# A first attention whose scores are computed a second time turned, with four heads stacked by a round trip through DRAM

## The chip, the cores and the metric

One core of a Trainium2 chip runs the kernel. The metric is the device time of one execution in microseconds, the median over the runs. Engines: TensorE (PE; PEld is its weight load), VectorE (DVE), ScalarE (ACT), GpSimd (POOL), SyncE (SP), and 16 DMA engines. Matrix products land in PSUM, eight banks of 128 partitions by 512 fp32 columns.

## The reference

Two layers on a sequence x of 16 batches by 128 tokens by 128 features. Each layer is a cross attention to a context of the same shape and a feed-forward part with experts:

```python
x = x + xattn0(layernorm(x), ctx)     # 16 heads of 8, with biases
x = x + ffn0(layernorm(x))            # shared expert + 8 experts, top 2 gates, exact gelu
x = x + xattn1(layernorm(x), ctx)     # 16 heads of 64
x = x + ffn1(layernorm(x))            # 8 experts, top 2, silu(gate) * up
```

The change touches `xattn0` alone:

```python
qh, kh, vh = split(q @ Wq.T + bq), split(k @ Wk.T + bk), split(v @ Wv.T + bv)   # 16 heads of 8
attn = softmax(qh @ kh.T * 8 ** -0.5)
out  = merge(attn @ vh) @ Wo.T + bo
```

## The kernel before

The program has four stages in a row: first attention, experts (`Experts`, X0: 9 experts, the shared one included, each 16 jobs of 512 tokens), second attention, sparse experts. Each engine runs an instruction stream of its own, written out by hand; a Python loop over units emits it, and semaphores order the engines. What stands at which unit is fixed by small tables (`OWN_STEPS`, `NEXT_STEPS`, `CONTEXT_STEPS`, `side_jobs`).

A *unit* of the attention is one batch (128 queries, 128 keys) by four heads (a *quad*). A *block* is the four batches of a *group* (512 tokens) with one quad, so four units; a group is four blocks, 16 units; there are four groups, 64 units. `n` is the unit number, `u` that inside its group.

For one group, `qk_job` projects context and normalized input to keys and queries (fp32, 128 features by 512 tokens). `head_keys` multiplies the keys by a mask per head, so that one fp32 matmul per unit gives the scores of four heads side by side (128 queries by 4 x 128 keys) without moving data between partitions: half of the masks run on VectorE (L1020), half on GpSimd (L938). Then, per unit:

- `score` (L770): the fp32 matmul into bank 0 or 1, four units ahead of the rest (`AHEAD`);
- `row_max` (VectorE, L984): negated maximum per query and head;
- `exps` (ScalarE, L882): four exponentials of 128 columns, each with its own bias and its sum read from the accumulator;
- `invert` (VectorE, L991) and the product with the inverse sums on GpSimd (L952);
- `turn` (L784): four fp32 transposes of the normalized weights, then a copy out of PSUM, by ScalarE (L890) and VectorE (L996) in turn;
- `weigh` (L804): per head a matmul of values (32 columns) and turned weights, into four 32-partition parts of one bank;
- per block, `out_copy` (VectorE, L1007); per group, four output projections of four matmuls each (L749) and their addition to x (L1046).

Between the units stand the norms of the next group and of the experts' input (`norm_stats` L305, `norm_power` on GpSimd L317, `norm_scale` L322, `norm_turn` L335, `norm_copy` L341, `norm_split` L346 and L348), the split of the context for the second attention (L353, L355), and on GpSimd the split of the first experts' weights (L1206, L1209).

SP issues all loads at the start, then the second expert's weights and, behind them, one large DMA that blanks the table `slots` (L1765), which the sparse experts need much later. The experts' first two hidden matmuls (`hidden`, `three`: L678 to L680, fp32r) are put among the last units of the attention.

## Time and profile before

| | |
|---|---|
| median of 3 runs | 826.18 us (823.63 to 826.93) |
| profiled execution | 822.52 us |
| its span, first to last instruction | 820.7 us |
| mean granted TensorE clock | 0.962 |
| TensorE busy | 704.7 us, 86% of the span |
| VectorE, ScalarE, GpSimd busy | 585.3, 536.4, 383.0 us |
| moved by DMA | 77.20 MB |

A row of the trace gives line, engine, operation, `out<-in` by the program's names (buffer numbers left out) and shapes; "idle before" is the time for which the engine stood still just ahead of it, with what ended it. The granted clock is a share of TensorE's full 2.4 GHz. An fp32 matmul of the program appears as two MATMUL rows. SPq is the queue of SP, with the time that issuing took.

### The profile page before, as it was taken

Reading aid. Unit: us, or ns where it says so; the run is one execution under the profiler, and the core shown is the slowest. Engines: PE = TensorE matmul, PEld = TensorE weight load, DVE = VectorE, ACT = ScalarE, POOL = GpSimd, SP = SyncE. Lnnn points to the kernel's source line nnn. Section 1 sums busy time; section 2 is a strip of 40 time slices with the busy share of each in tenths; the row PEclk is TensorE's granted clock in tenths of the full one; section 3 lists DMA queues with packets and bytes.
Section 4 is the critical chain, followed back from the end, with each engine's and each line's share of the span. In section 5 each row is a group of like instructions: output and inputs, shape, how many; then the busy total and the mean of one; then the engine's idle time right before and its main releaser. Section 6 shows DMA issues by size and latency. Waiting matters only on the chain.

```text
span 820.7 us, 15593 instructions
## 1 busy us (share of the span) xinstructions
PE 704.7 (86%) x4446; PEld 529.1 (64%) x4446; DVE 585.3 (71%) x1430; ACT 536.4 (65%) x1707; POOL 383.0 (47%) x356
## 2 busy tenths in 40 slices
PE   4697987888889999999998999989999986869980
PEld 2244545444767777787686767767777766769980
DVE  4769595887578888777878776687686673737664
ACT  1685664657467888988787877566577641637760
POOL 4687566663023333321502486587646242624551
PEclk9999998999999999999999999999999997979995
DMA  5000999000213222112200024033110006769935
GB/s 167 1 1 2 150 164 136 1 2 1 103 36 123 78 78 77 33 44 77 105 1 2 1 89 159 36 130 123 41 55 28 1 16 224 270 226 346 342 141 153
DMA packets 42267, 77.20 MB, mean 94 GB/s; under 512 B 5548, under 2 KB 32432, under 8 KB 37328
## 3 DMA queue, kind: packets, MB, share of 16 engines
q1 hardware_dynamic: 39696, 72.06, 29.8%
q0 software_dynamic: 2496, 4.24, 1.5%
q8 instruction: 35, 0.57, 0.3%
q14 instruction: 40, 0.33, 0.1%
HBM read 53.37 MB, written 23.82 MB: 94 GB/s over the span
## 4 chain that ended last, share of the span: by engine, by line
PE 58%; DVE 21%; issue 10%; DMA 4%; ACT 3%; POOL 2%; DVEq 0%; SPq 0%; POOLq 0%; ACTq 0%
PE bank L678 9%; PE bank L680 8%; PE bank L679 8%; PE bank L749 6%; PE bank L770 5%; PE bank L784 4%; DVE xn L322 3%; PE bank L1282 3%; PE bank L810 3%; PE bank L1283 3%; PE bank L1284 3%; DMA y<-slots 3%; DVE hl__x L1345 2%; DVE negmax L984 2%; ACT p L882 2%
## 5 line engine op out<-in xcount | busy, mean ns | idle before, releaser
L882 ACT ACTIVATE p<-bank,negmax 128x128 f32<-128x128 f32 x512 | 181.1, 374 | 73.0 <-DVE negmax L984 72.5
L952 POOL TENSOR_TENSOR p<-p,rtotal 128x512 f32<-128x512 f32 x128 | 134.8, 1058 | 94.7 <-DVE rtotal L991 94.6
L984 DVE TENSOR_REDUCE negmax<-bank 128x4 f32<-128x512 f32 x128 | 87.7, 686 | 81.1 <-PE bank L680 43.4
L1345 DVE TENSOR_TENSOR hl__x<-h__x,hh__x 128x512 fp32r<-128x512 f32 x144 | 116.0, 821 | 37.9 <-ACT hh__x L1334 36.2
L1332 ACT ACTIVATE h__x<-bank,b 128x512 f32<-128x512 f32 x144 | 99.1, 688 | 44.4 <-PE bank L680 24.0
L882 ACT ACTIVATION_READ_ACCUMULATOR p<-bank,negmax 128x1 f32 x512 | 109.5, 214 | 0.0
L784 PEld LDWEIGHTS bank<-ident,p 128*128 128x128 f32 x512 | 63.6, 143 | 53.4 <-issue 27.9
L1334 ACT ACTIVATE hh__x<-bank,b 128x512 fp32r<-128x512 f32 x144 | 98.0, 680 | 0.0
L784 PE MATMUL bank<-ident,p 128*128 128x128 f32 x512 | 79.7, 279 | 6.7 <-POOL p L952 5.8
L700 ACT ACTIVATE k_hi<-bank 128x512 fp32r<-128x512 f32 x64 | 38.2, 599 | 65.5 <-PE bank L680 64.0
L1206 POOL TENSOR_TENSOR w_both<-w_raw,zeros 128x512 fp32r<-128x512 f32 x18 | 26.6, 1476 | 115.9 <-PE bank L1284 100.0
L770 PE MATMUL bank<-k,q 128*128 128x512 f32 x128 | 73.5, 659 | 7.9 <-issue 3.7
L1521 POOL DMA_INDIRECT picked<-out__s,goal x46 | 45.0, 979 | 48.0 <-DVE goal L1645 39.5
L1282 PE MATMUL bank<-hh__x,w_both 128*128 128x512 f32 x144 | 57.7, 400 | 8.7 <-DVE hl__x L1345 6.5
L890 ACT ACTIVATE pt<-bank 128x512 f32<-128x512 f32 x96 | 58.9, 613 | 8.2 <-PE bank L810 6.9
L317 POOL TENSOR_TENSOR rstd<-veps,minus_half 128x4 f32<-128x4 f32 x16 | 17.2, 1074 | 95.2 <-DVE veps L311 95.2
L749 PE MATMUL bank<-wo,ot 128*128 128x128 f32 x384 | 50.6, 285 | 11.6 <-DVE x L1046 9.2
L678 PE MATMUL bank<-halves,w_both 128*128 128x512 f32 x144 | 58.0, 403 | 0.4 <-issue 0.4
L1284 PE MATMUL bank<-hh__x,w_both 128*128 128x512 f32 x144 | 57.1, 396 | 0.0
L1283 PE MATMUL bank<-hl__x,w_both 128*128 128x512 f32 x144 | 57.0, 396 | 0.0
L749 PEld LDWEIGHTS bank<-wo,ot 128*128 128x128 f32 x384 | 45.6, 194 | 17.2 <-DVE x L1046 11.1
L680 PE MATMUL bank<-halves,w_both 128*128 128x512 f32 x144 | 56.5, 393 | 0.0
(197 smaller groups left out, 1790.0 us busy)
## 6 DMA issues: line engine op xcount, KB each, us to landing
halves<-w_split SPq DMA_DIRECT2D x13, 1088.0 KB, 7.5
w_both<-w_split SPq DMA_DIRECT2D x10, 1088.0 KB
w_split<-w_both SPq DMA_DIRECT2D x8, 1088.0 KB, 5.0
slots<-blank SPq DMA_DIRECT2D x1, 8450.0 KB, 56.4
gate__x<-gate_rows SPq DMA_DIRECT2D x7, 1024.0 KB, 4.6
w_raw<-in_w SPq DMA_DIRECT2D x9, 512.0 KB, 4.3
y<-slots SPq DMA_DIRECT2D x23, 130.0 KB, 5.7
w_raw<-in_w SPq DMA_DIRECT2D x4, 544.0 KB, 5.9
```

The source lines that it names most:

```text
L678: pe.matmul(ps, w_lo, m_hi, start=True, stop=False)
L680: return pe.matmul(ps, w_hi, m_hi, start=False, stop=True)
L749: ins = pe.matmul(side_ps, A.ot[:, at + b * S:at + (b + 1) * S], A.wo[:, i * D:(i + 1) * D], start=(i == 0), stop=(i == parts - 1))
L770: ins = pe.matmul(ps[:, :], A.q[g % 2][:, tile(b)], A.k[block % 2][:, keys], start=True, stop=True)
L784: ins = pe.transpose(bank[2 + n % 2][:, j * 128:(j + 1) * 128], A.p[n % SLOTS][:, j * 128:(j + 1) * 128], ident[:, :])
L882: ins = act.activation(A.p[n % SLOTS][:, j * 128:(j + 1) * 128], bank[n % 2][:, j * 128:(j + 1) * 128], ACT.Exp, bias=negmax[:, col:col + ...
L952: p.tensor_tensor(pr, pr, rtotal[:, s:s + 4].rearrange("p (h o) -> p h o", o=1).to_broadcast([128, 4, 128]), ALU.mult).then_inc(A.normed, 1)
L984: v.tensor_reduce(negmax[:, s:s + 4], bank[n % 2][:, :].rearrange("p (h s) -> p h s", h=4), AX_X, ALU.max, negate=True).then_inc(A.maxed, 1)
L1282: pe.matmul(ps[:, :], lo, hh, start=(hb == 0), stop=False)
L1332: act.activation(X.h[r][:, :], bank[r][:, :], ACT.Gelu, bias=bias).then_inc(X.acted, 1)
L1334: act.activation(X.h_hi[r][:, :], bank[r][:, :], ACT.Gelu, bias=bias).then_inc(X.hi_done, 1)
L1345: v.tensor_tensor(X.h_lo[r][:, :], X.h[r][:, :], X.h_hi[r][:, :].bitcast(F32), ALU.subtract).then_inc(X.lo_done, 1)
```

## The change

`Attention` keeps only the second layer, unchanged. The first layer gets a class and functions of its own (`FirstAttention`, `first_tensor`, `first_scalar`, `first_vector`, `first_pool`, `first_sync`).

1. *Stacked operands.* Keys and queries of a group are split into a high and a low fp32r part. SP stores the parts to a DRAM scratch `stack`, in which each head has 32 rows: 8 high, 8 low, 8 high again for the keys (high, high, low for the queries), 8 zeros. Per block SP loads 128 rows (four heads) twice: once dense (128 by 512), once *apart*, four DMAs that put head j's 32 rows into its own 128 columns of a zeroed 128 by 2048 buffer. One fp32r matmul over the 128 rows then gives the scores of four heads.
2. *Scores twice.* The plain scores (queries by keys) serve only for the maxima, six units ahead. Per block the 16 maxima per query are transposed and spread by VectorE (`shift`). The turned scores (keys by queries) are a second pair of matmuls into bank 2 or 3: `pick` x `shift` adds the negated maxima, then dense keys x apart queries.
3. *One exponential per unit*, 512 columns, PSUM to SBUF. Its result is already turned and goes into `weigh` undivided. The values have a ninth column of ones (`VCOL`), so the sum comes out as a ninth row per head.
4. *Per block*: ScalarE copies the outputs, TensorE transposes them (four matmuls), VectorE inverts the sums and multiplies. *Per group*: one turn back, one output projection of four matmuls, one addition of 512 columns.
5. *Moved*: SP's load of the second expert's weights goes into the attention; the blanking of `slots` is issued by ScalarE behind the attention; the zeroing of the apart, pick, shift and value buffers on GpSimd is new. Norm steps are a unit earlier. The query scale is multiplied into the weights.

The core of the diff:

```diff
-OWN_STEPS = [{"stats": 1, "power": 2, "scale": 3, "turn": 4, "copy": 5, "bias": 6},
+OWN_STEPS = [{"stats": 0, "power": 1, "scale": 2, "turn": 3, "copy": 4, "bias": 6},
...
-NEXT_STEPS = [{"stats": 9, "power": 10, "scale": 11, "turn": 12, "copy": 13, "split": 15},
+NEXT_STEPS = [{"stats": 8, "power": 9, "scale": 10, "turn": 11, "copy": 12, "split": 14},
...
+            def score(n):
+                block, b = divmod(n, BPG)
+                pe.wait_ge(A.plain_in[block % 2], 80 * (block // 2 + 1))
+                until(pe, A.maxed, n - 1)
+                pe.matmul(bank[n % 2][:, :], A.dense["q"][block % 2][:, tile(b)],
+                          A.apart["k"][block % 2][:, b * 512:(b + 1) * 512], start=True, stop=True).then_inc(A.scored, 1)
...
+            def turn_max(block):
+                pe.wait_ge(A.maxed, 4 * (block + 1))
+                until(pe, bank6.read, bank6.before(("shift", block)))
+                at = A.negmax_at(4 * block)
+                pe.transpose(bank[6][0:4 * BPG, 0:128], A.negmax[:, at:at + 4 * BPG], ident[:, :]).then_inc(bank6.filled, 1)
...
+            def score_turned(n):
+                block, b = divmod(n, BPG)
+                ps = bank[2 + n % 2]
+                pe.wait_ge(bank6.read, bank6.done(("shift", block)))
+                pe.wait_ge(A.turned_in[block % 2], 80 * (block // 2 + 1))
+                until(pe, A.exped, n - 1)
+                pe.matmul(ps[:, :], A.pick[:, tile(b)], A.shift[block % 2][:, :], start=True, stop=False)
+                pe.matmul(ps[:, :], A.dense["k"][block % 2][:, tile(b)],
+                          A.apart["q"][block % 2][:, b * 512:(b + 1) * 512], start=False, stop=True).then_inc(A.turned, 1)
...
+            for n in range(NU + 3):
+                if n + A.ahead < NU:
+                    score(n + A.ahead)
+                if n < NU:
+                    score_turned(n)
+                if n % BPG == 2 and n // BPG + 1 < NU // BPG:
+                    turn_max(n // BPG + 1)
+                if 1 <= n <= NU:
+                    weigh(n - 1)
+                if n % 4 == 2 and n > 4:
+                    turn_heads(n // 4 - 1)
+                for job in A.projections(n):
+                    project(*job)
+                for g in A.outs_at(n, 4):
+                    turn_out(g)
+                for g in A.outs_at(n, 6):
+                    project_out(g)
+                for g in A.values_at(n):
+                    values(g)
...
+            def exps(n):
+                act.wait_ge(A.turned, n + 1)
+                until(act, A.weighed, n - 2)
+                act.activation(A.pt[n % 3][:, :], bank[2 + n % 2][:, :], ACT.Exp).then_inc(A.exped, 1)
...
+            def shift(block):
+                v.wait_ge(bank6.filled, bank6.upto(("shift", block)))
+                until(v, A.turned, 4 * (block - 1))
+                r = 4 * BPG
+                v.tensor_tensor(A.shift[block % 2][0:r, :].rearrange("p (j q) -> p j q", j=4),
+                                bank[6][0:r, 0:128].rearrange("p (o q) -> p o q", o=1).to_broadcast([r, 4, 128]),
+                                A.own_head[:, :].rearrange("p (j o) -> p j o", o=1).to_broadcast([r, 4, 128]),
+                                ALU.mult).then_inc(bank6.read, 1)
...
+            def load(block, plain, whole, landed):
+                g, quad = divmod(block, QUADS)
+                for job in range(2):
+                    sp.wait_ge(A.stored[job], 48 * (g + 1))
+                col = lambda w: slice("kq".index(w) * GROUP, "kq".index(w) * GROUP + GROUP)
+                rows = stack[g % 2][quad * 128:(quad + 1) * 128, :]
+                sp.dma_start(A.dense[plain][block % 2][:, :].bitcast(F32), rows[:, col(plain)]).then_inc(landed[block % 2], 16)
+                wide = A.apart[whole][block % 2][:, :].rearrange("p (b j s) -> p b j s", b=BPG, j=4).bitcast(F32)
+                for j in range(4):
+                    r = slice(32 * j, 32 * j + 32)
+                    sp.dma_start(wide[r, :, j, :], rows[r, col(whole)].rearrange("r (b s) -> r b s", b=BPG)
+                                 ).then_inc(landed[block % 2], 16)
...
+            sp.wait_ge(A.zero_rows, 64)
+            sp.wait_ge(A.cleared, 1)
+            store(0)
+            load_plain(0)
+            load_turned(0)
+            load_plain(1)
+            for k in range(blocks):
+                if k + 2 < blocks:
+                    if (k + 2) % QUADS == 0:
+                        store((k + 2) // QUADS)
+                    load_plain(k + 2)
+                if k + 1 < blocks:
+                    load_turned(k + 1)
+                if k == 6:
+                    load_weights(sp, X0, 1)
```

`load_plain(block)` waits until the plain scores of block - 2 are computed, `load_turned(block)` until the turned scores of block - 2 are. `store(g)` is six DMAs of 256 KB, three for the keys and three for the queries, each set behind its own low part. Projections of the next group stand at units 3 and 5, its values at unit 12; turn-out, copy, output projection and addition of the group before at units 4, 5, 6 and 7.

## Rows read from the trace of the kernel before

**Rows 1.** Stretches: busy us (instructions) of PE, PEld, DVE, ACT, POOL; clock; DMA; GB/s.

```profile
20.00:203.00 183.00, 150.07 (x1036) 81.05 (x1035) 139.53 (x318) 116.59 (x557) 117.88 (x110) 0.96 0.37 51
...
216.00:436.00 220.00, 210.89 (x926) 165.14 (x925) 175.78 (x316) 180.21 (x286) 55.96 (x34) 1.00 0.18 65
```

**Rows 2.** Groups by line, us 20 to 200: busy us, mean ns, idle before.

```profile
L882 ACT ACTIVATE p<-bank,negmax 128x128 f32<-128x128 f32 x256 | 90.9, 376 | 67.3 <-DVE negmax L984 66.8
...
L952 POOL TENSOR_TENSOR p<-p,rtotal 128x512 f32<-128x512 f32 x63 | 67.4, 1074 | 30.9 <-DVE rtotal L991 30.9
...
L984 DVE TENSOR_REDUCE negmax<-bank 128x4 f32<-128x512 f32 x64 | 43.8, 684 | 36.9 <-PE bank L770 36.8
...
L996 DVE COPY pt<-bank 128x512 f32<-128x512 f32 x30 | 20.0, 668 | 5.0 <-PE bank L804 4.8 <-issue 0.2
```

**Rows 3.** TensorE in order of time, a quiet stretch: start us, us, instructions.

```profile
190.91 1.12 PE L770 MATMUL bank<-k,q 128*128 128x512 f32 x2
191.88 0.60 PE L784 MATMUL bank<-ident,p 128*128 128x128 f32 x4
192.41 0.43 PE L804 MATMUL bank<-pt,v 128*32 128x128 f32 x8
192.76 1.12 PE L770 MATMUL bank<-k,q 128*128 128x512 f32 x2
```

**Rows 4.** VectorE in order of time: norm scalings and statistics.

```profile
103.34 4.05 DVE L322 TENSOR_SCALAR xn<-x,meanvar,rstd 128x128 f32<-128x128 f32 x4
...
192.68 0.86 DVE L305 BATCH_NORM_STATS2 stats<-x 128x6 f32<-128x128 f32 x4
...
213.45 1.12 DVE L322 TENSOR_SCALAR xn<-x,meanvar,rstd 128x128 f32<-128x128 f32 x4 [0.30 <-POOL rstd L317]
```

**Rows 5.** The start in order of time.

```profile
11.90 0.51 SPq L1742 DMA_DIRECT2D ct<-in_ct  x1
...
18.57 3.48 PE L770 MATMUL bank<-k,q 128*128 128x512 f32 x4
...
27.55 0.66 PE L784 MATMUL bank<-ident,p 128*128 128x128 f32 x4
```

**Rows 6.** The end of the attention in order of time.

```profile
201.81 0.66 PE L784 MATMUL bank<-ident,p 128*128 128x128 f32 x4
...
202.62 1.28 ACT L1332 ACT_TABLE_LOAD   x1
...
203.91 0.69 ACT L1332 ACTIVATE h__x<-bank,b 128x512 f32<-128x512 f32 x1
...
210.47 0.47 PE L678 MATMUL bank<-halves,w_both 128*128 128x512 f32 x1 [0.43 <-issue]
...
210.78 0.39 PE L679 MATMUL bank<-halves,w_both 128*128 128x512 f32 x1
...
211.01 0.40 PE L680 MATMUL bank<-halves,w_both 128*128 128x512 f32 x1
```

**Rows 7.** DMA issues (KB each, us to landing), and one stretch as in rows 1.

```profile
slots<-blank SPq DMA_DIRECT2D x1, 8450.0 KB, 56.4
...
wo<-in_wo SPq DMA_DIRECT2D x1, 512.0 KB, 7.2
...
result<-x SPq DMA_DIRECT2D x4, 256.0 KB, 2.3
...
12.00:16.00 4.00, 2.50 (x6) 1.17 (x5) 3.16 (x3) 1.37 (x2) 3.18 (x3) 1.00 1.03 337
```

**Rows 8.** Two stretches as in rows 1.

```profile
128.00:132.00 4.00, 0.81 (x11) 0.48 (x10) 3.71 (x8) 0.54 (x3) 3.75 (x5) 0.88 1.27 161
132.00:136.00 4.00, 4.00 (x14) 2.97 (x14) 0.00 (x0) 2.04 (x8) 2.82 (x3) 0.50 1.26 162
```

**Rows 9.** In order of time: the gate rows' loads and their first use.

```profile
242.70 1.75 SPq L1177 DMA_DIRECT2D gate__x<-gate_rows  x4
...
255.09 0.74 DVE L1367 SCALAR_TENSOR_TENSOR weighted_x<-bank,b,gate__x 128x512 f32<-128x512 f32 x1
```

More of the change, by code:

```diff
@@ L132, in norm_at, with side_jobs @@
     return at
[L135 to L138 removed]
+def side_jobs():
+    at = {-1: [("V", b) for b in range(0, BPG, 2)]}
     for n in range(NU):
@@ L813, in weigh @@
-                ins.then_inc(A.weighed, 1)
-            if l == 0:
-                pe.wait_ge(A.w_loaded, 16 * A.n_loads)
-            else:
-                pe.wait_ge(wo1_in, 16)
-                pe.wait_ge(aw_split, 2)
-                pe.wait_ge(bank6.read, bank6.done(("head", H - 1)))
-                pe.wait_ge(layers[0][1].hi_done, layers[0][1].per * E0)
-            values = A.side_at[-1]
-            if l == 0:
-                for job in range(2):
-                    qk_job(0, job)
-                    side_job(*values[job])
-                for job in values[2:]:
-                    side_job(*job)
+                    pair, half = divmod(j, 2)
@@ new lines, in weigh @@
+                    at = b * 256 + j * 64
+                    col = pair * 256 + (b % 2) * 128
+                    ins = pe.matmul(ps[64 * half:64 * half + 64, col:col + 128],
+                                    A.v[block % 2][:, at:at + 64], pt[:, tile(j)], start=True, stop=True)
+                ins.then_inc(A.weighed, 1)
+            pe.wait_ge(wo1_in, 16)
+            pe.wait_ge(aw_split, 2)
+            pe.wait_ge(bank6.read, bank6.done(("head", H - 1)))
+            pe.wait_ge(X0.hi_done, X0.per * E0)
@@ L1046, in side @@
-                    v.tensor_tensor(xs, side_ps, xs, ALU.add).then_inc(turns.read, 1)
-            if l == 0:
-                for block in range(2):
-                    for j in range(2):
-                        head_keys(block, j)
-                for job in A.side_at[-1]:
-                    side(*job)
+                    v.wait_ge(bo_added, NG + item // BPG + 1)
+                    v.tensor_tensor(x[:, tile(item)], turns.psum[:, 0:D], x[:, tile(item)], ALU.add).then_inc(turns.read, 1)
@@ new lines, in first_pool @@
+        def first_pool(p, A):
+            for n in range(NU):
+                if n == 4:
+                    p.wait_ge(late_in, 16 * N_LATE)
+                    add_bias(p, 0, 0)
+                for item in norm_at(0, n, "power"):
+                    norm_power(p, *item)
+                for item in norm_at(0, n, "bias"):
+                    add_bias(p, *item)
+                for e, first in enumerate((9, 33)):
+                    if first <= n < first + 16 and (n - first) % 4 == 0:
+                        piece = (n - first) // 4
+                        split_weights(p, X0, e, e, piece // 2, piece % 2)
@@ L1259, in hidden @@
             if isinstance(e, int) and e == 0 and j == 2:
-                for spare in (bank2, bank3):
-                    pe.wait_ge(spare.read, len(spare.order))
+                pe.wait_ge(A0.exped, NU)
             if isinstance(e, int) and e == 0 and hb == 0:
```

650 lines of the change are left out of this document (368 added, 282 removed).

## The prediction

> **What bounds the kernel now.** I read the busy times by stretch first. In the first attention (us 20 to 203) no engine alone is the bound [rows 1]: TensorE is busy 150 of 183 us, VectorE 140, ScalarE 117, GpSimd 118. The same view shows the expert stage behind it at 211 of 220 us, so what the attention gives back isn't taken up there, and what it saves comes off the end.
>
> Then the groups of lines inside the attention. One unit (a batch by four heads) takes four exponentials, a row maximum, a division on GpSimd and an fp32 score matmul [rows 2]. The largest waits are ScalarE's on the row maximum (66.8 us) and VectorE's on the scores (36.8 us): the engines wait for each other in turn. In a quiet stretch TensorE sets the pace, 1.85 us from score to score [rows 3]: score 0.97, transposes 0.53, weighing 0.35. The mean is (201.81 - 27.55)/63 = 2.77 us from the first transposes to the last [rows 5, 6]. The difference is VectorE's bursts: four scalings of a norm took 4.05 us beside a busy GpSimd and 1.12 us beside an idle one [rows 4].
>
> **The change part by part.** I work on the time between the first unit's turned scores and the last one's, which take the transposes' place.
>
> *TensorE, per unit.* Out go the fp32 score (0.97) and the transposes (0.53). In come three fp32r matmuls of 512 columns: one plain score, and pick plus turned score. Such matmuls start 0.23 us apart [rows 6], so 0.70. Weighing stays 0.35, and I add 0.05: 1.10. Per block of four units come the turn of the maxima, 0.2, and four transposes of outputs, 0.55. Per group of 16: two fp32 projections 1.75, values 0.9, turn-out 0.55, output projection 0.9 (512 fp32 columns like a score's 0.97), two norm turns 1.1. Sum per group: 17.6 + 3.0 + 5.2 = 25.8 us.
>
> *VectorE, per unit* the row maximum stays, 0.68 [rows 2]. The reciprocal, every second copy (0.67 [rows 2]) and the head masks go. Per block: the shift (512 columns out of PSUM, taken at 0.69) and the division (a reciprocal of 16 columns, a product of 128, 0.5). Per group: two low parts 1.5, values 0.7, output 0.7, two norm items at 2.7 (statistics 0.86 [rows 4], aggregates, scaling 1.3), their split 1.1, the context's 1.1. Sum: 11 + 4.8 + 10.5 = 26.3 us. I take the uncontended prices, because GpSimd loses its 67.4 us of divisions [rows 2] and the masks.
>
> *ScalarE* makes one exponential of 512 columns (below by 0.376, that of 128 columns [rows 2]; above by four of those; taken 0.69, a Gelu of that size [rows 6]) where it made four with a read each: about 1.0 us a unit with its copies. *GpSimd* is off the path.
>
> *How the two full engines fit together.* Both need about 26 us a group, but not at the same places. The scores have two banks and VectorE may be two units late; at each block's end its shift must come before the next turned score. By quarters of a group, the later engine: units 0 to 3: 6.8 (TensorE: two norms' worth of extras); 4 to 7: 7.6 (TensorE: second projection, turn-out, output); 8 to 11: 7.3 (VectorE: norm, output, division); 12 to 15: 6.9 (VectorE: values, splits). That is 28.6, and 0.4 at each of four shifts where TensorE waits for maximum, then shift: 30.2. Four groups 121, less 5 as the first has no outputs and the last no next projection: 116 us.
>
> *The round trip through DRAM.* A load is five issues of about 0.48 us on SP, 2.4 us; the last is issued at 1.9 and lands 2 to 3 us behind (a 256 KB transfer took 2.3 from issue to landing [rows 7]; taken 2.7 as it queues behind the others): 4.6 us. Bandwidth: 512 KB at between 337 GB/s (start) and 153 GB/s (8450 KB of the clear in 56.4 us) [rows 7] is 1.6 to 3.4 us. Buffers are free one block (7.5 us) ahead, and plain and turned loads alternate, so in mid-group they are hidden. If that cover went, a block could not be shorter than the load plus what stands ahead on SP. At a new group it isn't hidden: the second projection is at unit 5 (TensorE done 2.0 us into it), high 0.8, low 0.8, three stores 1.4 and landing 2.3, then the load 4.6, together 11.9 us; the score of the new group is due five units (9.2 us) after that unit began. Stall 2.5 us, three times: 7.5. Each such hole can also cost the clock: before, after a stretch in which TensorE was busy 0.81 of 4 us the granted clock was 0.50 [rows 8], its lower level of 1.2 GHz. One such stretch per hole loses 2 us: 6. GpSimd's remaining work beside VectorE: 3.5. Stage: 116 + 7.5 + 6 + 3.5 = 133 us.
>
> The Trainium skill, "DMA: Bandwidth & Descriptors", "Rules for kernel authors", speaks against the loads: transfers to disjoint partitions should be one transfer, and under 64 KB it is mostly overhead; each load here has four pieces of 64 KB. Were each of them paid in full, one after the other, a load would take some 11 us. The trace has four 512 KB transfers issued one behind the other of which the last landed 7.2 us after its own issue, so overlapped [rows 7]; this is the rival "in series" below.
>
> *The start.* Before, the first scores are at 18.57 and the first transposes at 27.55 [rows 5]. After, SP issues 28 transfers ahead of the attention's own, three more than before; the 24th started at 11.90 [rows 5], 0.48 us each. Then come four for the zero rows, until about 16, and they land near 20.5. Six stores until 23.5, landed 25.8; plain load of block 0 at 30.4, turned 32.8, plain load of block 1 landed near 35.0. The first four scores lie in that time (cold, 1.7 us per fp32 score [rows 5], fp32r a quarter). Scores 4 and 5, their maxima and the shift: first turned score at 37.5. So the pipe begins 10 us later than before.
>
> *The end.* Before, from the last transposes to the experts' third hidden matmul 8.7 us [rows 6]. After: exponential, weighing, copy, transposes, division, turn, copy, output projection, about 6.7 us; then ScalarE must still issue the big clear (0.7) and load its table (1.28 [rows 6]) before its first Gelu, which it had done early before. So 8.3 to 9: no change taken.
>
> *The experts.* The clear of the slots (8.4 MB, 56.4 us [rows 7]) moves from beside the attention to beside the experts. There weights have a whole expert's time; the gate rows, issued from 242.70 and first used at 255.09 [rows 9], 12.4 us later, have 5 us to spare even if they land like the 7.2 us of a queued 512 KB. I cost it at 0; were it doubled once more beside the clear, it would cost 2 to 4 us, once or twice.
>
> *The sum.* The last turned score is at 37.5 + 133 = 170.5; the last transposes were at 201.8: 31.3 us less. Profiled execution 822.5 - 31.3 = 791. The runs' median is 3.7 above the profiled time: 795.
>
> **Rivals.**
> 1. *Dense packing.* The bursts even out and each group costs its engine sum, 26.3, no clock loss: 4 x 26.3 + 3 = 108, 25 less: 770. For it: six scores ahead. Against it: two banks, order fixed by hand. The range 768 to 780.
> 2. *Loads pace the blocks.* If landing takes 5 us instead of 2.3, issue and queue make a block 9.5 us: 152 us for 16, 12 less than before: 814.
> 3. *In series: slower.* The stage breaks even when a block takes (201.8 - 37.5)/16 = 10.3 us. At 11 us (above) it is 176, plus 12: 838. Against it: the overlapped landings [rows 7].
> 4. *The clock: slower.* TensorE waits for VectorE every block. If it ran at 1.2 GHz for half of the stage, its 103 us grow by 52 beyond what VectorE covers, perhaps 45: 840; it decides from a third of the stage on. For it, the drop after a thin stretch [rows 8]; against it, TensorE was idle a fifth of the stage before and the granted clock stayed 0.96 [rows 1]. By the Trainium skill, "TensorE: Matmul & The Clock Gate", Part 4, transposes don't count as activity; the new unit has fewer of them.
> 5. *The experts pay.* Clear, gates and late Gelus take 10 us back: 805.
>
> **How the numbers follow.** Chances: my sum (780 to 812) 0.56; dense 0.16; loads pace 0.10; experts pay 0.06; serial loads 0.06; clock 0.06. The range reaches from the dense case to above the paced one: 772 to 822. 0.5% (4 us) is what this kernel's measurement can tell. Faster: 0.56 + 0.16 + 0.10 + 0.05 = 0.87; same 0.04; slower 0.09.
>
> **What would show it.** The first score near 30 us and the first turned score near 37.5; fp32r score matmuls 0.23 us apart; blocks of 7 to 8 us with waits for a landing only at group borders; four norm scalings at 1.1 to 1.6 us; TensorE and VectorE both over 75% busy; experts 8.7 us behind the last turned score. A wait for a landing in every block, a granted clock well under 0.9, or a stage over 150 us would make it wrong.

## The result, and the profile after

The changed kernel takes 821.18 us (median of 20 runs, 817.07 to 827.1); the kernel before, timed beside it, 824.91 us (20 runs, 820.2 to 831.21). The ratio is 0.9955, 95% interval 0.9937 to 0.9974: it is faster, by 0.45%, just inside what I had called "the same". I had forecast 795 us. The profiled spans are 817.9 us after and 820.7 before; the readings of this section are from these two profiles.

Four moments divide the span. The first is the pipe's start (the first transposes before, the first turned score after), then the last of these, then the experts' third hidden matmul, then the last hidden matmul of the experts.

| us | before | after | forecast |
|---|---|---|---|
| pipe starts | 27.55 | 43.58 | 37.5 |
| last unit | 201.81 | 188.70 | 170.5 |
| third hidden matmul | 210.47 | 195.19 | 179 |
| last hidden matmul | 433.7 | 430.6 | 402 |
| span | 820.7 | 817.9 | |

So the attention did become shorter, by 15.3 us at the third hidden matmul, and the experts behind it became longer: 430.6 - 195.19 = 235.4 us where they took 433.7 - 210.47 = 223.2. The longer experts take back 12.2 of the 15.3. What follows the experts is the same (387.3 and 387.0 us).

The busy times by stretch, of after, answer to [rows 1]; first the attention, then the part of it from the first turned score to the last, then the experts, then 8 us around the border between groups 0 and 1. Columns as there.

```profile
20.00:189.00 169.00, 122.66 (x870) 68.58 (x870) 93.02 (x219) 53.94 (x95) 21.16 (x18) 0.92 0.51 148
43.60:188.70 145.10, 113.24 (x851) 63.61 (x850) 85.72 (x205) 52.94 (x93) 21.16 (x18) 0.91 0.48 137
195.00:430.60 235.60, 216.05 (x934) 169.16 (x934) 179.39 (x329) 184.02 (x292) 56.78 (x35) 0.97 0.44 102
64.00:72.00 8.00, 3.69 (x17) 2.41 (x18) 0.69 (x1) 0.60 (x1) 0.00 (x0) 0.68 0.70 197
```

Every engine has less work in the attention: TensorE 123 us where it had 150, VectorE 93 for 140, ScalarE 54 for 117, GpSimd 21 for 118. But TensorE is busy 73% of the stretch and VectorE 55%, where I wanted over 75% of both. From the first turned score to the last, TensorE is busy 113 us, at a clock of 0.91, where my sum had 4 x 25.8 = 103 at full clock, and VectorE 86 where it had 4 x 26.3 = 105; in both sums I then took 5 us off. So the 145 us of this stretch are not explained by either engine's work; the larger part of the miss is waiting. In the experts TensorE's granted clock is 0.97, before it was 1.00.

The groups of lines of after, us 20 to 189, answer to [rows 2].

```profile
L1170 DVE TENSOR_REDUCE negmax_b<-bank 128x4 f32<-128x512 f32 x64 | 43.4, 686 | 56.4 <-PE bank L1005 56.4
L1178 DVE TENSOR_TENSOR shift<-bank,own_head 16x512 fp32r<-16x512 f32 x16 | 10.7, 669 | 0.0
...
L1108 ACT ACTIVATE pt<-bank 128x512 f32<-128x512 f32 x63 | 37.6, 598 | 102.4 <-PE bank L1022 102.4
...
L1005 PE MATMUL bank<-wkq_hi,dense_q 128*128 128x512 f32 x32 | 18.9, 604 | 26.9 <-DMA wkq_hi<-stack 26.4 <-DVE negmax_b L1170 0.5
L1005 PE MATMUL bank<-wkq_lo,dense_q 128*128 128x512 f32 x32 | 17.4, 549 | 1.6 <-DMA wkq_lo<-stack 1.4 <-DVE negmax_b L1170 0.2
```

The prices of single instructions are near those I took: shift 0.67 us for 0.69, exponential 0.60 for 0.69. TensorE's wait for DMA in front of the plain scores is 26.4 us, in only four places (11.7 at the start, the rest at the three new groups), and the row maxima of VectorE, which could have run ahead, wait 56.4 us for scores.

**Where the stage's time lies.** These are the gaps from one turned score to the next, in us, for the first and the last group of 16 units, taken from the start times of line 1022:

```
group 0: 1.3 1.9 1.4 5.2 1.2 2.1 2.9 1.6 1.2 6.9 3.1 1.8 2.1 1.2 1.7 1.6   sum 37.4
group 3: 1.2 1.2 1.7 1.6 1.6 1.2 2.6 1.7 1.2 1.0 2.4 1.7 1.0 1.0 1.4       sum 22.8
```

Groups 1 and 2 look like group 0 with larger holes (7.8 and 6.9; 7.8 and 6.2) and sums of 41.8 and 43.1. The last group prepares no next one: 22.8/15 = 1.5 us a unit. The other three have two holes each, behind unit 3 and behind unit 9.

The hole behind unit 9 is the new group's round trip through DRAM (behind group 0, SP and TensorE, in order of time):

```profile
59.12 1.62 SPq L1267 DMA_DIRECT2D stack<-q_lo  x1
...
63.15 0.34 SPq L1278 DMA_DIRECT2D dense_q<-stack  x1
63.54 1.86 SPq L1282 DMA_DIRECT2D wkq_hi<-stack  x4
...
68.31 0.79 PE L1005 MATMUL bank<-wkq_hi,dense_q 128*128 128x512 f32 x1 [5.13 <-DMA wkq_hi<-stack]
```

The last store lands 3.9 us behind its issue, then come five load issues, and the last of the loads lands 3.3 us behind its own issue: 9.2 us from 59.12 to 68.31.

The hole behind unit 3 is a chain through the one PSUM bank (bank 6) that shift, key projection and norm turn share (group 1, all engines, in order of time):

```profile
84.23 3.16 DVE L316 TENSOR_SCALAR xn<-x,meanvar,rstd 128x128 f32<-128x128 f32 x4
...
87.31 0.68 DVE L1170 TENSOR_REDUCE negmax_b<-bank 128x4 f32<-128x512 f32 x1
87.91 0.67 DVE L1178 TENSOR_TENSOR shift<-bank,own_head 16x512 fp32r<-16x512 f32 x1
...
88.64 1.12 PE L990 MATMUL bank<-ct,wk 128*128 128x512 f32 x2 [2.63 <-DVE shift L1178]
89.80 0.69 ACT L1102 ACTIVATE k_hi<-bank,bk 128x512 fp32r<-128x512 f32 x1 [3.51 <-PE bank L990]
90.52 0.75 DVE L1160 SCALAR_TENSOR_TENSOR k_lo<-bank,bk,k_hi 128x512 fp32r<-128x512 f32 x1 [1.94 <-ACT k_hi L1102]
91.33 1.11 PE L329 MATMUL bank<-ident,xn 128*128 128x128 f32 x4 [1.57 <-DVE k_lo L1160]
```

Each row begins about when the one above it has ended. The norm scaling ahead of the shift takes 3.16 us, beside a GpSimd that splits expert weights at that moment (experiment 5 tests this).

The start of after, in order of time, answers to [rows 5].

```profile
7.06 9.92 DVE L316 TENSOR_SCALAR xn<-x,meanvar,rstd 128x128 f32<-128x128 f32 x4 [2.10 <-POOL rstd L311]
...
8.38 1.79 POOL L2010 MEMSET wkq_hi<- 128x2048 f32 x1
...
15.38 2.75 SPq L1967 DMA_DIRECT2D stack<-zeros  x4
...
24.19 0.52 SPq L1267 DMA_DIRECT2D stack<-k_hi  x1
...
35.87 1.19 PE L1005 MATMUL bank<-wkq_hi,dense_q 128*128 128x512 f32 x2 [11.66 <-DMA wkq_hi<-stack]
...
43.58 0.63 PE L1022 MATMUL bank<-apart_q,dense_k 128*128 128x512 f32 x1
```

Four scalings take 9.92 us beside GpSimd's zeroing of the new tiles. The stores wait until 24.19 for the zero rows, which in the chain of waits land 6.8 us behind their last issue at 17.37.

Last, the experts. First, three rows of after's DMA list (KB each, median us to landing):

```profile
slots<-blank ACTq DMA_DIRECT2D x1, 8450.0 KB, 67.8
...
gate__x<-gate_rows SPq DMA_DIRECT2D x4, 256.0 KB, 12.8
...
gate_rows<-combine_t SPq DMA_DIRECT2D x1, 64.0 KB, 9.9
```

Then, in order of time, the clear's issue, the gate rows' loads and their first use, which answer to [rows 9], and the longest waits for it:

```profile
193.63 0.66 ACTq L1991 DMA_DIRECT2D slots<-blank  x1
...
238.15 2.04 SPq L1380 DMA_DIRECT2D gate__x<-gate_rows  x4
...
250.40 0.75 DVE L1569 SCALAR_TENSOR_TENSOR weighted_x<-bank,b,gate__x 128x512 f32<-128x512 f32 x1 [8.37 <-DMA gate__x<-gate_rows]
```

```profile
DVE weighted_x L1569 <- DMA gate__x<-gate_rows: 8.4, 1, 8.4
PE bank L1442 <- DVE wkq_lo L1452: 7.7, 1, 7.7
```

The stretch around this wait, and the experts of before from their third hidden matmul to the last, columns as in [rows 1]:

```profile
240.00:270.00 30.00, 22.35 (x91) 17.11 (x91) 17.61 (x35) 16.42 (x26) 7.43 (x6) 0.83 0.78 174
```

```profile
210.50:433.70 223.20, 212.42 (x930) 166.15 (x931) 178.38 (x328) 181.08 (x287) 57.33 (x35) 1.00 0.19 69
```

And the same transfers in the list of before, where the clear, issued at 86.46 inside the attention, had landed at about 143:

```profile
gate__x<-gate_rows SPq DMA_DIRECT2D x4, 256.0 KB, 3.8
...
gate_rows<-combine_t SPq DMA_DIRECT2D x1, 64.0 KB, 1.5
```

The clear is in flight from 194 to 261. The store of the gate rows and their load fall into it: 9.9 us (before 1.5) and 12.8 us (before 3.8). VectorE's first use waits 8.4 us; behind it on VectorE is the low part for which TensorE then waits 7.7. In [rows 9] there were 12.4 us between issue and use, with room for both. The 7.7 us, and 3.6 us by which TensorE's busy time in the experts grew at the lower clock (216.05 for 212.42), are 11.3 of the 12.2 us.

### The profile page after: what moved, and what is told of

It reads as the page before. It is cut to its first block, busy times and chain, and to the rows that moved or that the text cites. A ratio compares the mean times of both kernels' runs of the same rounds, so it can differ in the third digit from the quotient of the medians.

```text
span 817.9 us, 14473 instructions
## 1 busy us (share of the span) xinstructions
PE 676.1 (83%) x4254; PEld 516.4 (63%) x4254; DVE 541.4 (66%) x1321; ACT 474.8 (58%) x1247; POOL 288.0 (35%) x271
## 4 chain that ended last, share of the span: by engine, by line
PE 53%; DVE 18%; DMA 11%; issue 9%; SPq 4%; ACT 3%; POOL 1%; DVEq 0%; POOLq 0%; ACTq 0%
PE bank L637 8%; PE bank L639 7%; PE bank L638 7%; PE bank L687 4%; DMA y<-slots 3%; PE bank L728 3%; DVE hl__x L1547 3%; PE bank L1484 3%; PE bank L1485 2%; PE bank L1486 2%; PE bank L710 2%; DMA stack<-q_lo 2%; DVE xn L316 2%; DMA gate__x<-gate_rows 1%; PE bank L1005 1%
## 5 line engine op out<-in xcount | busy, mean ns | idle before, releaser
L1108 ACT ACTIVATE pt<-bank 128x512 f32<-128x512 f32 x64 | 38.2, 598 | 103.2 <-PE bank L1022 103.2
L783 ACT ACTIVATE p<-bank,negmax 128x128 f32<-128x128 f32 x256 | 90.2, 373 | 5.7 <-DVE negmax L837 5.7
L814 POOL TENSOR_TENSOR p<-p,rtotal 128x512 f32<-128x512 f32 x64 | 66.4, 1043 | 63.8 <-DVE rtotal L844 63.7
L1170 DVE TENSOR_REDUCE negmax_b<-bank 128x4 f32<-128x512 f32 x64 | 43.4, 686 | 56.4 <-PE bank L1005 56.4
L837 DVE TENSOR_REDUCE negmax<-bank 128x4 f32<-128x512 f32 x64 | 44.0, 688 | 44.2 <-PE bank L639 43.6
L637 PE MATMUL bank<-halves,w_both 128*128 128x512 f32 x144 | 58.7, 407 | 0.0
L638 PE MATMUL bank<-halves,w_both 128*128 128x512 f32 x144 | 57.2, 397 | 0.0
L639 PE MATMUL bank<-halves,w_both 128*128 128x512 f32 x144 | 57.1, 396 | 0.0
L783 ACT ACTIVATION_READ_ACCUMULATOR p<-bank,negmax 128x1 f32 x256 | 54.7, 213 | 0.0
L666 DVE TENSOR_TENSOR k_lo<-bank,k_hi 128x512 fp32r<-128x512 f32 x64 | 43.4, 678 | 16.2 <-ACT k_hi L659 16.1
L1854 DVE TENSOR_TENSOR h__s<-bank,act__s 128x256 f32<-128x256 f32 (+1 forms) x69 | 29.2, 423 | 22.7 <-ACT act__s L1800 22.1
L790 ACT ACTIVATE pt<-bank 128x512 f32<-128x512 f32 x64 | 39.5, 617 | 6.6 <-PE bank L728 6.6
## 6 DMA issues: line engine op xcount, KB each, us to landing
slots<-blank ACTq DMA_DIRECT2D x1, 8450.0 KB, 67.8
```

Source lines behind the costliest of these rows:

```text
L637: pe.matmul(ps, w_lo, m_hi, start=True, stop=False)
L638: pe.matmul(ps, w_hi, m_lo, start=False, stop=False)
L639: return pe.matmul(ps, w_hi, m_hi, start=False, stop=True)
L783: ins = act.activation(A.p[n % SLOTS][:, tile(j)], bank[n % 2][:, tile(j)], ACT.Exp, bias=negmax[:, col:col + 1], scale=1.0, accum_out=tot ...
L814: p.tensor_tensor(pr, pr, rtotal[:, s:s + 4].rearrange("p (h o) -> p h o", o=1).to_broadcast([128, 4, 128]), ALU.mult).then_inc(A.normed, 1)
```

## The experiments

Each time is a median. The ratio behind it is to the kernel before, timed beside it, with its 95% interval; after itself stands at 0.9955.

**1. The clear issued later.** It leaves its place ahead of the first Gelu and is issued from the experts' loop, behind the gate rows' loads.

```
-            act.wait_ge(blanked, 1)
-            act.dma_start(slots..., blank...).then_inc(cleared_slots, 16)
...
         def body of ffn_scalar:
+                    if first and j == 26:
+                        act.wait_ge(blanked, 1)
+                        act.dma_start(slots..., blank...).then_inc(cleared_slots, 16)
```

> The changed kernel, with one edit: ScalarE issues the blanking of the slots (8.4 MB) not in front of the experts' first Gelu but between the Gelus of job 25 and 26 of the first two experts, after the gate rows' loads. Theory 'experts pay': in the changed kernel the third hidden matmul starts 15.3 us earlier than before, but the experts then last 12.2 us longer, because gate rows stored, gate loads and weight loads share the DMA engines with the blanking (a gate load landed after 12.8 us instead of 3.8). Expected: 10 to 12 us less than the changed kernel, experts' length back to 223 us from 235. Rival 'late table and clock': the experts start slower because ScalarE's table load and Gelus come late and the clock fell to half at us 200: expected no more than 2 us less.

812.98 us, 0.9842 (0.981 to 0.9874): 1.1% below after, about 8 to 9 us where 10 to 12 were expected. The experts' stretch and the gate rows' load:

```profile
197.80:422.80 225.00, 213.04 (x934) 166.54 (x933) 180.39 (x329) 183.73 (x292) 57.35 (x35) 1.00 0.53 107
```

```profile
slots<-blank ACTq DMA_DIRECT2D x1, 8450.0 KB, 81.0
...
gate__x<-gate_rows SPq DMA_DIRECT2D x4, 256.0 KB, 4.2
```

The clear is still beside the experts and takes longer itself (81.0 us), yet the experts are back to 225.0 us and a clock of 1.00. Weight loads of 512 KB beside it took 13.5 and 14.1 us here (issued at 266.84 and 290.29), and TensorE did not wait for them. So it isn't the clear's bandwidth on the whole that costs, but that it is in flight when a small transfer is urgent. The attention, in which nothing was edited, took 2.6 us longer in this profile, with a granted clock of 0.84 (us 20 to 190): that is how much two profiles of the same stage can differ.

**2. The kernel before with the clear moved alone.**

```
-            sp.wait_ge(blanked, 1)
-            sp.dma_start(slots..., blank...).then_inc(cleared_slots, 16)
...
             (behind the first attention)
+            act.wait_ge(blanked, 1)
+            act.dma_start(slots..., blank...).then_inc(cleared_slots, 16)
```

> The kernel before, with one edit: the blanking of the slots is issued by ScalarE behind the first attention, as in the changed kernel, instead of by SP at us 86. It does the moved part of the change alone. Theory 'experts pay': the experts last 10 to 13 us longer than their 223, and the attention gains at most 2 us from the missing DMA traffic: 8 to 12 us slower than before, 1.0% to 1.5%. Rival: the blanking disturbed the old attention (us 88 to 140, where the granted clock and the pace were low) as much as it disturbs the experts: within 2 us of before.

837.88 us beside 827.29, 1.0123 (1.0084 to 1.0163): slower by 1.2%. The third hidden matmul is at 210.79 (before 210.47), so the old attention gained nothing from the clear's absence. It had been in flight there from 86.46 to about 143, and SP issued no other transfer in that time. The last hidden matmul is at 448.0: the experts take 237.2 us. The wait:

```profile
DVE weighted_x L1367 <- DMA gate__x<-gate_rows: 10.0, 1, 10.0
```

Moved alone, the clear costs the old kernel 10.6 us. The cost belongs to this part of the change and not to the turned scores.

**3. The clear inside the changed attention,** issued by ScalarE at unit 20.

```
+                if n == 20:
+                    act.wait_ge(blanked, 1)
+                    act.dma_start(slots..., blank...).then_inc(cleared_slots, 16)
```

> The changed kernel, with one edit: ScalarE issues the blanking inside the attention, behind the exponential of unit 20, about where it stood in the kernel before. Theory: the experts get their 223 to 225 us back, but the block loads now share the engines with it for about 70 us (some seven blocks); a load's landing goes from 2.7 us to 6 or more, so blocks wait for loads and the attention loses 8 to 20 us: between 2 us less and 8 us more than the changed kernel. Rival: block loads have a block's time of cover, which swallows the longer landing: the attention loses under 3 us and the time is like that of the run with the blanking in the experts' second half, 813.

840.17 us, 1.0153 (1.0112 to 1.0194), 2% above after and well over the 8 us that were expected at most. The experts take 225.4 us, but the last turned score is at 215.7. The largest part is one wait, at the border behind group 1 (in order of time):

```profile
130.12 0.79 PE L1005 MATMUL bank<-wkq_hi,dense_q 128*128 128x512 f32 x1 [22.77 <-DMA wkq_hi<-stack]
```

The stretch around it, with the clear in flight from 95 to 173, columns as in [rows 1]:

```profile
90.00:160.00 70.00, 37.29 (x237) 20.75 (x235) 25.68 (x66) 15.03 (x26) 5.82 (x5) 0.72 1.11 189
```

The gap behind unit 9 of group 1 is 24.5 us where it was 6.9; group 2's is 9.7 for 6.2, and the last gap of group 1 is 6.8 for 1.6. The others, where loads are a block ahead, stayed within 1.0 us of after's, or were shorter. The granted clock of the stretch is 0.72. So in the changed kernel the clear had to leave this part of the attention: both stages have short transfers on the path, and the place between the stages was the wrong one too.

**4. A second bank for the norm turns,** so that they don't stand behind the key projection.

```
-            return bank7 if (phase == 2 and g) or phase == 3 else bank6
+            return bank7 if (phase == 2 and g) or phase == 3 or (phase == 0 and g) else bank6
...
-                    pe.wait_ge(bank6.read, bank6.done(("norm", 0, g)))
+                    pe.wait_ge(norm_turns(0, g).read, norm_turns(0, g).done(("norm", 0, g)))
```

> The changed kernel, with one edit: the turn of the next group's normalized input (norm_turn of phase 0, at unit 3) goes to bank 7 instead of bank 6. Theory 'one bank in a row': the gap of 7.8 us between the turned scores of units 3 and 4 (5.2 in the first group) comes from bank 6, which serves in turn the shift, the key projection and the norm turn, so TensorE stands still while ScalarE's high and VectorE's low part of the keys are made. Expected: that gap falls to 3 to 4 us, 3 x 3 to 4 us less in the attention, 9 to 12 us less than the changed kernel. Rival 'VectorE is the late one': the gap stays over 6 us, since shift and norm come late on VectorE anyway; less than 3 us gained.

819.15 us, 0.9903 (0.9859 to 0.9946). Gaps behind unit 3: 3.2, 5.2 and 6.8 where they were 5.2, 7.8 and 7.8. The third hidden matmul comes 4.7 us earlier than in after (190.53), the last only 2.2 (428.4). The gaps fell by 1.0 to 2.6 us where 3 to 4 were expected: the bank is one cause and not the only one.

**5. GpSimd's weight splits start behind the norm scaling.**

```
                     norm_power(p, *item)
+                    p.wait_ge(xn_ready, NORM_NO[item] + 1)
```

> The changed kernel, with one edit: behind each norm power in the first attention GpSimd waits until that norm's scaling is done before it goes on to split weights. Theory: the gap at unit 3 has two causes one behind the other, bank 6 (seen in the run with bank 7, where the gaps went from 5.2, 7.8 and 7.8 to 3.2, 5.2 and 6.8) and scalings of 3 to 4 us beside GpSimd's splits; alone, this edit brings the scalings to 1.1 us and takes 1 to 2.5 us off each such gap: 3 to 6 us less in the attention, 2 to 5 less in all. Rival: bank 6 alone sets the gap and the late scaling hides beneath it: no change.

817.88 us, 0.9925 (0.9895 to 0.9954). The scaling:

```profile
84.40 1.12 DVE L316 TENSOR_SCALAR xn<-x,meanvar,rstd 128x128 f32<-128x128 f32 x4
```

1.12 us for 3.16; gaps behind unit 3 are 5.2, 5.0 and 5.5. The third hidden matmul is 5.2 us earlier, the last 3.0.

**6. The start: zero rows on ScalarE's queue, and GpSimd's zeroing behind the first scaling.**

```
-            sp.wait_ge(blanked, 1)
-                    sp.dma_start(scratch...[:, 3 * HD0:, job * GROUP:(job + 1) * GROUP], zeros...)
...
+            act.wait_ge(blanked, 1)
+                    act.dma_start(scratch...[:, 3 * HD0:, job * GROUP:(job + 1) * GROUP], zeros...)
...
+            p.wait_ge(xn_ready, 1)
```

> The changed kernel, with two edits at the start: GpSimd's zeroing of the large buffers waits until the first norm's scaling is done, and the four DMAs that zero the scratch rows are issued by ScalarE's queue at the very start instead of by SP behind its 28 loads. Theory: the first scaling took 9.9 us beside the zeroing (1.6 before) and the zero rows landed 6.5 us after issue, at 24.2, together they put the first store at 24.2; expected first store at 17 to 18, first turned score 6 us earlier (37 instead of 43), 5 to 7 us less in all. Rival: the round trip itself (store, landing, load, landing) sets the start and the loads of x and weights queue behind the zero rows instead: under 2 us.

819.79 us, 0.9936 (0.9913 to 0.9959). Two rows of it, the scaling and the first score:

```profile
9.89 1.11 DVE L316 TENSOR_SCALAR xn<-x,meanvar,rstd 128x128 f32<-128x128 f32 x4 [4.81 <-POOL rstd L311]
...
32.55 1.19 PE L1005 MATMUL bank<-wkq_hi,dense_q 128*128 128x512 f32 x2 [13.30 <-DMA wkq_hi<-stack]
```

The scaling falls from 9.92 to 1.11 us, the zero rows land in 4.2 us for 6.5, and the first turned score is at 39.6 for 43.58. The shares of the two edits aren't separated. The first store starts at 19.95, where 17 to 18 was expected: SP also waits until all of GpSimd's zeroing is done, which now ends at 19.86. The third hidden matmul is 5.6 us earlier, the last 5.0, the median only 1.4 us, where 5 to 7 were expected.

Experiments 4 to 6 can't be told from after by their medians: their intervals touch that of after. What they show is in their rows.

**7. No stores for later groups.** This kernel leaves out the keys and queries of groups 1 to 3, so its output is wrong; it only prices the stores and the wait for them. Two more lines drop the waits for these stores ahead of the high and low parts.

```
-                    sp.wait_ge(A.stored[job], 48 * (g + 1))
+                    sp.wait_ge(A.stored[job], 48)
-                rows = stack[g % 2][quad * 128:(quad + 1) * 128, :]
+                rows = stack[0][quad * 128:(quad + 1) * 128, :]
-                        store((k + 2) // QUADS)
```

> The changed kernel without the stores of groups 1 to 3: every block is loaded from the first group's rows of the scratch, so keys and queries of the later groups are left out and no load waits for a store; all other work is unchanged. It prices the round trip at the group borders. Theory: the gap of 6.9 us between the turned scores of units 9 and 10 is TensorE waiting for the load behind the stores; it falls to about 1.5, 3 x 5 us: 12 to 16 us less. The sum of the prediction had 2.5 us of wait and 2 us of clock per border: by it 12 us less would be 3 x 4.5 = 13.5. Rival: the bandwidth of the loads holds back every block: the other gaps of 2 to 4 us shrink too and the gain is over 20 us.

809.05 us, 0.9796 (0.9754 to 0.9838): 1.6% below after, 12 us. The gap behind unit 9 is 1.2 us in all three groups (6.9, 6.9 and 6.2 in after), the gap behind unit 3 stays at 5.0, 8.4 and 7.8. The third hidden matmul is 15.1 us earlier. With the stores gone and all loads kept, the holes at the borders are gone: the loads alone, now free to start early, are hidden; the whole round trip isn't.

**8. Experiments 1, 4, 5 and 6 together.** The diff is theirs.

> Four edits together: blanking between jobs 25 and 26 of the experts, the norm turn in bank 7, the start (zeroing after the first scaling, zero rows on ScalarE's queue), and a new one: behind each norm power in the first attention GpSimd waits until that norm's scaling is done, before it splits weights (in the run with bank 7, the remaining gap at unit 3 had a scaling of four at 4 us beside two splits, then the shift, and TensorE waiting 2.6 us for it). Theory, summed from the single runs: 9 for the blanking, 4 for bank 7, 4 to 5 for the start, 2 to 4 for the splits, against the changed kernel: 821 - 20 = 801. Rival: what one edit frees the next wait takes; 808.

797.06 us, 0.9626 (0.9586 to 0.9666). Gaps behind unit 3 are 3.4, 3.2 and 3.2, at the border 6.6, 6.0 and 6.0. Of the causes of the hole behind unit 3, each removed alone leaves 5 to 7 us in the later groups; with both removed 3.2 are left. The last turned score is at 171.8, the third hidden matmul at 178.26, the last at 403.0: the experts take 224.8 us.

**9. That, with projections two units and one unit earlier (and the norm's copy one unit earlier), and high parts stored as soon as they are there.**

```
-                return [(g + 1, job) for job, at in enumerate((3, 5)) if u == at and g < NG - 1]
+                return [(g + 1, job) for job, at in enumerate((1, 4)) if u == at and g < NG - 1]
...
-                    sp.wait_ge(bank6.read, bank6.done(("qk", 0, g, job)))
+                    sp.wait_ge(A.kq_high, 2 * g + job + 1)
```

> The four edits, and the round trip at the group borders started earlier: the keys of the next group are projected at unit 1 and stored at once, the queries at unit 4 instead of 5, the high parts are stored as soon as they exist and not behind the low part. Theory 'the border is a chain that starts too late': the queries' landing comes 3 to 4 us earlier, the border gap falls from 6.9 us to about 3, three times: 10 to 12 us less than the four edits alone, 790. By the run without later stores a border is worth 4.3 us in all, so 13 is the most. Rival: the hole is SP's issue time (each of 8 issues 0.5 to 0.6) and bandwidth, which stay: under 4 us less.

793.09 us, 0.9586 (0.9553 to 0.9619). Gaps behind unit 3 fall to 1.9, 1.6 and 1.6, but in part they have only moved: in groups 1 and 2 the gaps behind units 1 and 2 rise from 1.2 and 1.8 to 2.1 and 2.9, and the sums of the three groups go from 34.7, 36.8 and 38.0 to 35.1, 36.3 and 36.1. The border's gaps stay at 7.3, 7.0 and 5.9, where about 3 was expected. SP's order explains it: the keys' stores stand behind a load of the running group that waits for its buffer, so all six stores leave in one batch, 84.03 to 87.97 in group 1, and the last lands 5.0 us behind its issue, at 92.4 where it was 92.7 in experiment 8.

**10. That, with the keys' three stores issued by ScalarE.**

```
-                for job in range(2):
+                for job in range(1 if g else 0, 2):
...
         (ScalarE, a unit behind the keys' projection, once both parts are there)
+                        for i, part in enumerate((A.high[0], A.low[0], A.high[0])):
+                            act.dma_start(stack[g % 2]..., part...).then_inc(A.stored[0], 16)
```

> The four edits and the early border, and in addition ScalarE's queue issues the keys' stores at unit 2 instead of SP. In the run before it, SP stood at the gate of a turned load until us 83.8 of the second border, so all six stores went out one behind another from 84.0 to 88.0 and landed at 92.4, no earlier than without the earlier projections. Theory 'one queue in order': with the keys' stores on another queue the queries' stores start and land 2 to 4 us earlier, and the border gaps fall from about 6.7 to 3 to 5 us: 5 to 9 us less than 793. Rival: the landing is bound by the engines' bandwidth or by its own latency of 4 to 5 us behind the last store, and the gap stays: within 2 us of 793.

789.48 us beside 824.48, 0.9576 (0.9538 to 0.9615). This is the best version: 4.2% below the kernel before. Its turned scores, from the view of one tile (ns min, median, max; first and last start):

```profile
L1022 PE MATMUL bank<-apart_q,dense_k x64: 388/391/628, 39.9 to 165.2; 128*128 128x512 f32 x64
```

The border behind group 1, in order of time:

```profile
85.70 0.61 SPq L1281 DMA_DIRECT2D stack<-q_lo  x1
90.32 0.34 SPq L1292 DMA_DIRECT2D dense_q<-stack  x1
...
95.04 0.79 PE L1005 MATMUL bank<-wkq_hi,dense_q 128*128 128x512 f32 x1 [3.05 <-DMA wkq_hi<-stack]
```

From the first turned score to the last it takes 125.2 us. The gaps at the border are 5.2, 4.8 and 4.0. It is the same chain, 85.70 to 95.04 being 9.3 us, begun earlier; the store takes 4.6 us. By medians it isn't separated from experiment 9.

**The experts' stretch over all kernels** is the clearest evidence on the clear (one profile each):

| clear issued | experts, us |
|---|---|
| inside the old attention (before) | 223.2 |
| inside the changed attention (3) | 225.4 |
| inside the experts (1, 8, 9, 10) | 225.0, 224.8, 228.7, 226.3 |
| right behind the attention (after, 4, 5, 6, 7) | 235.4, 237.9, 237.6, 236.0, 238.1 |
| right behind it, old attention (2) | 237.2 |

The first three rows, 223.2 to 228.7 us, and the last two, 235.4 to 238.1, don't overlap. The wait of 7.7 us in front of line 1442 goes with them: in the six kernels of the last two rows TensorE stands still at this matmul for 7.7 to 11.0 us, and in the other six TensorE has no gap over 6 us in the experts. Experiments 4 to 7 also show why the repairs of the attention paid less alone than together: with the clear in the way, an earlier end of the attention came with experts 0.6 to 2.6 us longer. By the ratios the four repairs gave 3.3% together, and 2.1% as the sum of the four one by one.

## Why the prediction was wrong

The direction was right and the size was not. That 821.18 still lies inside the stated range of 772 to 822 is luck: its upper end came from loads that pace every block, which did not happen. By the profiles, 31.3 us less was forecast for the attention and nothing for the experts; measured were 15.3 less and 12.2 more. From forecast to result the terms are -31.3, start +6.1, stage +12.1, end -2.2, experts +12.2, the rest +0.3: together -2.8, the difference of the spans.

**The experts, costed at 0: wrong.** This 12.2 and the stage's 12.1 are the two large misses. I wrote that the gate rows "have 5 us to spare even if they land like the 7.2 us of a queued 512 KB". The load landed in 12.8 us, and it was late before it began, as the 64 KB store it waits for took 9.9 us. I had taken a transfer queued behind three others as the worst row. No row of the kernel before shows a transfer issued beside the clear, as SP issued none while it was in flight: the price of 0 had no row under it, and a change that puts the clear beside other transfers needed one. Rival 5 had named the mechanism with 10 us, close to the 8.4 and the lower clock that followed, but at a chance of 0.06. Experiments 1 and 2 show it from both sides (-1.1% and +1.2%). The Trainium skill, "DMA: Bandwidth & Descriptors", "Issuing engines are not separate DMA queues", says that transfers started by different engines run on the same 16 DMA engines and interleave. The trace agrees: putting the clear on ScalarE's queue did not keep SP's gate rows from going from 3.8 to 12.8 us.

**The start, 37.5: it was 43.58.** SP's 28 transfers were ahead as I had said: the four for the zero rows were issued from 15.38 to 18.1 (I had until 16). The last landed at 24.2 instead of 20.5, so the stores began 3.7 us late. The six stores took 3.8 us to issue for 3.0 and landed 3.3 us later for 2.3, so the first score came at 35.9 for 30.4; from there to the first turned score it was 7.7 us for 7.1. I had no term for the scaling beside GpSimd's zeroing, 9.92 us; with it and the zero rows' queue changed, 4.0 of the 6.1 came back.

The Trainium skill, "SBUF — State Buffer", "SBUF: two separate sides", says that VectorE, in some of its modes, and GpSimd share a pair of ports under an exclusive lock, held for a whole instruction while the other is blocked. The traces agree that the scalings get longer beside GpSimd: 9.92 us beside zeroings of up to 1.79 us each, 1.11 without; 3.16 beside weight splits of 1.3 us each, 1.12 without. They also show a wait longer than one instruction: at the start the first two scalings took 8.9 and 8.8 us, across six zeroings in a row.

**The stage, 133: it was 145.1, and the two terms behind it were both off.** A unit costs 1.5 us where no next group is prepared (the last group), and everything outside the two kinds of hole sums to 145.1 - 31.8 = 113.3 us. I had 116 of engine work, 6 of clock and 3.5 of contention, 125.5: 12 too much (VectorE's work, which set two of the four quarters, was sized at 105 and measured 86). The holes, each counted as its gap less 1.5, are 31.8 where I had 7.5: 24 too little.
- *Border, 2.5 each: it was 5.4, 5.4 and 4.7.* The stall was the right mechanism (my own terms, 11.9 less 9.2, give 2.7 and not 2.5). The term mis-sized is the store's landing, taken 2.3 from a transfer of the quiet end of the kernel; it was 3.9, 4.7 and 4.3, and the load took 5.2 for 4.6. Experiment 7 shows that without the stores the hole is gone.
- *Unit 3: not in my sum at all.* 3.7, 6.3 and 6.3 us. I summed each engine's work by quarters and took the later engine; a chain that goes VectorE, TensorE, ScalarE, VectorE, TensorE through one bank costs the sum of its links, and no engine's total shows it. I had also taken "the uncontended prices, because GpSimd loses its 67.4 us of divisions", but what remained of GpSimd's work, the weight splits, stood exactly beside the scalings: 3.16 us where I had 1.3. Experiments 4, 5 and 8 show both causes. The last 1.7 us of this hole, 3.2 less 1.5, went with the earlier projection of experiment 9, but came back in part at units 1 and 2.
- *Clock, 6.* The granted clock is 0.92 over the stage (before 0.96) and 0.68 in the 8 us around the first border. The step is right in kind. The two profiles of the same stage at 0.92 and 0.84 (experiment 1) lie 2.6 us apart, 145.1 and 147.8, so by an estimate from these the clock isn't what made the difference.

**The end, no change: 2.2 us better.** From the last turned score to the third hidden matmul it took 6.5 us; before 8.7. The clear's issue at 193.63 and the table load at 194.38 did come ahead of the first Gelu, as I had said, but the third hidden matmul didn't wait for that Gelu.

**The rivals.** Dense packing (770) didn't come about in after. Its pace of 26.3 us a group isn't out of reach: the last group takes 22.8 us for 15 gaps, about 24 for 16, but it prepares no next group; with all edits a group that does still takes 34 (experiment 10). Loads that pace every block, and serial loads, are refuted: in mid-group there is no such wait, and the four 64 KB pieces of a load land within 5.2 us of the load's first issue, not 11. A stage at 1.2 GHz is refuted by the granted clock.

## What to carry to other kernels

A very large transfer that nobody waits for has a price all the same, paid by the next small transfer that somebody does wait for; before moving it, list every store and load on the critical path in its new 60 to 80 us, and put it behind the last of them. A stage summed by engines needs a second sum: for each point where something new begins, the chain through all engines and through the buffer they share, link by link. For the landing time of a transfer take the row of a busy stretch, not that of a quiet one, for a round trip takes it twice.

## What the runs showed of the hardware

- Beside the 8450 KB clear, a 64 KB store went from 1.5 to 9.9 us and four 256 KB loads from a median of 3.8 to 12.8; a 512 KB weight load (aw_raw_k_x) from 3.3 to 13.1. With the clear in the attention one round trip of stores and loads cost a wait of 22.8 us.
- The clear itself took 56.4 us inside the old attention, where no other transfer was issued beside it, 67.8 behind the attention, 75.0 there in the old kernel, and 81.0 in the middle of the experts, which then took 225.0 us (before 223.2).
- A group's three stores of 256 KB for the queries left SP within 2 us, and the last landed 3.9, 4.7 and 4.3 us behind its issue in after, with no clear beside them; the keys' last, a few us ahead of them, 3.0 to 3.1. Over the experiments the queries' last store took 3.1 to 5.4 us; beside the clear, in experiment 3, it took 11.8 and 7.1.
- What follows the experts took between 387 and 393 us in profiles of kernels that don't differ there (387.3 in after, 392.5 in experiment 8, 392.8 in experiment 10). This is why an anchor in the middle moves more than the median does, and its cause stays open.
